# Attention kernel on one core: ScalarE takes the exponentials of the scores ahead of the logarithm of the variances

### What does this kernel compute?

```python
x = iter_norm_whiten(x, gamma0, beta0)          # whitening over all tokens, 16 images of 56 x 56 x 64
t = to_tokens(x)
# window attention: each token sees 16 neighbours on either side, queries = keys = values
u = ln(t)
scores = einsum('bnd,bnwd->bnw', u, windows(u)) * D ** -0.5
out = einsum('bnw,bnwd->bnd', softmax(scores), windows(u))
t = t + ln(out) * gamma1 + beta1
t = t + moe(ln(t))                              # 8 experts, top 2, gelu between two layers
```

### Which lines change?

In ScalarE's order of a step the exponentials of the scores, with their wait on TensorE's scores, move from behind the logarithm and the exponential of the variances to ahead of them. Instructions, operands and semaphores stay as they are.

```diff
--- before.py
+++ after.py
@@ -517,6 +517,12 @@
 
                     wait(act, s_gap, im + 1)
                     a.activation(top[:, 3, :], top[:, 2, :], ACT.Exp).then_inc(s_gexp, 1)
+                if has(2):
+                    q = g - 2
+                    wait(act, s_s, q + 1)
+
+                    a.activation(prob[:, :, :].rearrange("p b q -> p (b q)"),
+                                 p34[0:KEYS].rearrange("p a n -> p (a n)")[:, 0:NB * H * BLK], ACT.Exp, scale=SCALE).then_inc(s_p, 1)
                 lo, hi = norms(has)
                 if lo < hi:
 
@@ -524,12 +530,6 @@
                     a.activation(sm[:, 6, lo:hi, :], sm[:, 4, lo:hi, :], ACT.Ln, scale=1.0 / C).then_inc(s_ln, 1)
                     wait(act, s_ln, g + 1)
                     a.activation(sm[:, 7, lo:hi, :], sm[:, 6, lo:hi, :], ACT.Exp, scale=-0.5).then_inc(s_r, 1)
-                if has(2):
-                    q = g - 2
-                    wait(act, s_s, q + 1)
-
-                    a.activation(prob[:, :, :].rearrange("p b q -> p (b q)"),
-                                 p34[0:KEYS].rearrange("p a n -> p (a n)")[:, 0:NB * H * BLK], ACT.Exp, scale=SCALE).then_inc(s_p, 1)
 
             cur = {}
 
```

### Where does the old version spend its time?

One profiled execution on the slowest core, in us unless ns is written; L12 is line 12 of the kernel. 1 busy time (PEld: TensorE's weight loads), 2 busy tenths in 40 slices (PEclk: granted clock), 3 DMA queues, 4 the chain that ended last, 5 costly groups with the idle time before them and its releaser, 6 DMA issues.

```text
span 1250.5 us, 27348 instructions
## 1 busy us (share of the span) xinstructions
PE 1140.2 (91%) x8766; PEld 793.1 (63%) x8766; DVE 888.6 (71%) x2519; ACT 687.7 (55%) x1239; POOL 209.9 (17%) x230
## 2 busy tenths in 40 slices
PE   7858988888988888889876999999999999999998
PEld 7837777777877777777764455555555555555554
DVE  6934656777676666767687887777777777777775
ACT  0025666665656666666653655555555555555553
POOL 6112333332323333333332000000000000000000
PEclk9958888997888889888885999999999999999999
DMA  9411111111111111111010111111111111121111
GB/s 296 169 23 24 56 46 47 47 45 45 45 45 44 45 44 45 45 44 45 30 45 30 30 48 48 45 50 45 44 44 44 44 48 48 44 51 44 44 44 37
DMA packets 128104, 65.80 MB, mean 53 GB/s; under 512 B 111520, under 2 KB 126112, under 8 KB 127280
## 3 DMA queue, kind: packets, MB, share of 16 engines
q1 hardware_dynamic: 118976, 51.93, 16.1%
q10 hardware_dynamic: 8064, 12.85, 2.7%
q0 software_dynamic: 1008, 0.43, 0.2%
HBM read 39.48 MB, written 25.69 MB: 52 GB/s over the span
## 4 chain that ended last, share of the span: by engine, by line
PE 60%; DVE 19%; ACT 12%; issue 8%; DMA 1%; DVEq 0%; ACTq 0%; SPq 0%; POOL 0%; POOLq 0%
PE p L1115 15%; PE p L1090 14%; PE p L1100 9%; PE p L944 5%; DVE sm L749 4%; PE p L934 4%; DVE st L758 4%; DVE arena L629 3%; PE p L927 3%; ACT xt_s L455 2%; ACT arena L488 2%; ACT sq L494 2%; PE p L942 2%; PE p L1111 2%; PE p L947 2%
## 5 line engine op out<-in xcount | busy, mean ns | idle before, releaser
L554 ACT ACTIVATE arena<-p,b_s 128x896 f32<-128x896 f32 x224 | 224.8, 1005 | 229.4 <-PE p L1090 229.4
L855 DVE TENSOR_TENSOR arena<-arena,p 128x896 f32<-128x896 f32 x224 | 243.7, 1088 | 126.6 <-PE p L1100 123.0
L1115 PE MATMUL p<-arena,w_s 128*64 128x448 f32 x896 | 215.7, 560 | 0.3 <-DVE arena L855 0.3
L749 DVE TENSOR_REDUCE sm<-sq 128x14 f32<-128x896 f32 (+1 forms) x59 | 61.3, 1039 | 161.3 <-ACT sq L494 148.0
L1090 PE MATMUL p<-thl,w_hi 128*128 128x448 f32 x448 | 164.8, 449 | 0.5 <-DVE thl L829 0.5
L1100 PEld LDWEIGHTS p<-arena,selector 128*128 128x128 bf16 x448 | 25.4, 97 | 161.5 <-issue 116.1
L1090 PE MATMUL p<-thl,w_lo 128*128 128x448 f32 x448 | 127.6, 366 | 0.0
L1100 PE MATMUL p<-arena,selector 128*128 128x448 bf16 x448 | 124.4, 359 | 3.4 <-DVE arena L855 2.9
L409 POOL TENSOR_TENSOR yb<-yb,bet 128x448 f32<-128x448 f32 x56 | 59.2, 1056 | 322.4 <-DVE xn_s L791 322.4
L1058 PE MATMUL p<-arena 128*96 128x128 f32 x784 | 106.4, 276 | 0.0
L1058 PEld LDWEIGHTS p<-arena 128*96 128x96 f32 x784 | 100.7, 167 | 3.5
(11 more groups left out here) (179 smaller groups left out, 2081.3 us busy)
## 6 DMA issues: line engine op xcount, KB each, us to landing
tn_spill<-tnt_s ACTq DMA_DIRECT2D x56, 224.0 KB, 2.0
arena<-tn_spill SPq DMA_DIRECT2D x56, 224.0 KB, 3.4
arena<-in_x_dram SPq DMA_DIRECT2D x112, 96.0 KB, 2.1
out_dram<-arena SPq DMA_DIRECT2D x112, 96.0 KB, 1.8
resid<-in_x_dram SPq DMA_DIRECT2D x6, 1568.0 KB, 13.1
resid<-in_x_dram SPq DMA_DIRECT2D x6, 384.0 KB, 7.5
arena<-in_x_dram SPq DMA_DIRECT2D x112, 16.0 KB, 2.0
out_dram<-arena SPq DMA_DIRECT2D x112, 16.0 KB, 1.7
```

What stands on the lines that cost most here:

```text
L554: a.activation(hid[:, j % 2, :].rearrange("p (h n) -> p h n", h=H), (p34 if j % 2 == 0 else p56)[:, :, 0:CH], ACT.Gelu, bias=b1_s[:, j:j + ...
L749: v.tensor_reduce(sm[:, 0, of, :], sq[:, of, :, 0:C], AX.X, ALU.add).then_inc(s_red, 1)
L855: v.tensor_tensor(gated[:, j % 2, :].rearrange("p (h n) -> p h n", h=H), hid[:, j % 2, :].rearrange("p (h n) -> p h n", h=H), p01[:, :, 0: ...
L1115: last = t.matmul(p2[64 * h:64 * h + 64, 0:CH], w2_s[:, j, :], gated[:, j % 2, h * CH:(h + 1) * CH], start=False, stop=(j == 3))
```

### How fast was the old version?

| what | value |
|---|---|
| time, median of 3 (lowest to highest) | 1251.09 us (1249.44 to 1251.91) |
| the profiled execution: its time, its span | 1252.34 us, 1250.5 us |
| mean granted TensorE clock, whole span | 0.919 |
| mean granted TensorE clock, 320 to 700 us | 0.86 |
| busy over the span: PE, DVE, ACT, POOL | 91%, 71%, 55%, 17% |
| busy from 320 to 700 us: PE, DVE, ACT | 327.79, 273.12, 220.94 of 380 us |
| exponentials of the scores (L531) | 56, 895 ns each, starting from 98.5 to 653.2 us |
| TensorE idle before y (L942) | 65.2 us, 63.7 of it until xt_s (L455) was done |

### What did the forecast say?

A loop through ScalarE, TensorE and VectorE bounds the attention stage's 56 steps; about 20 us from full-clock plus 4 us from low-clock steps, about 22 us without filling steps, gives 1229 us, range 1211 to 1245.

### Did it help?

The kernel now needs 3.5% less time.

| | before | after |
|---|---|---|
| time, median | 1251.18 us (1249.44 to 1251.91, 4 runs) | 1207.09 us (1203.77 to 1209.14, 4 runs) |
| ratio after to before | | 0.9647, 95% interval 0.9622 to 0.9672 |
| span of the profiled execution | 1250.5 us | 1206.0 us |
| mean granted TensorE clock, whole span | 0.919 | 0.955 |
| the same, 150 to 550 us | 0.88 | 0.95 |

All of it came in the attention stage: its 55 steps took 47.2 us less in the traces, and what lies behind the last xt_s took 623.0 us before (1250.5 - 627.5) and 625.8 us after. Routing is VectorE's choice of the experts, from about 190 us on a few operations in most steps. A step over 10 us is not always one at the lower clock: of the 12 after the change four ran at 0.99 or 1.00 of full clock, where the loop over images starts anew.

A forecast was written before the change was run, and what follows sets the result against it.

The forecast's parts named there:

- What bounds the stage: Attention stage: a loop through logarithm, xt_s, TensorE's y and VectorE's reductions bounds each step; scores' exponentials stand in it unneeded, 0.80 us.
- The term for full-clock steps: Attention steps with TensorE at full clock: some 35 steps gain 0.57 us each (estimate 0.55 to 0.6), about 20 us.
- The give-back: Product with the probabilities waits for VectorE's t_s, so comes only about 0.14 us earlier against 0.80; the logarithm then waits.
- The term for low-clock steps: Attention steps at the low granted clock: 21 steps gain 0.2 to 0.25 us each, about 4 us in sum.
- the 22 us of the forecast: Whole attention stage: summed gain of full-clock and low-clock steps, about 24 us, about 22 us without the filling steps.
- The gain of a step that stays at the low clock: Attention steps at the low granted clock: each expected about 0.25 us shorter, summed at 0.2 to 0.25 us.
- The risk that the clock would fall further: Low-clock steps: held logarithm delays Newton steps, t_s and product, clock falls further, time near 1257 us; slower given 0.10.

### Why was the prediction wrong in size?

The main cause of the measured gain of 44 us is that two things happened where one was forecast: the loop of every step became shorter, and TensorE, no longer idle 1.3 us before y, kept its full clock in most steps. The second was shown by itself: with four idle-filling matmuls in the old order, which shorten nothing, the kernel took 1225.8 us against 1249.76 us of before on the same chip, 24 us less. The rest, about 20 us, is the shorter loop.

- **What bounds the stage: right.** The prediction read a loop through ScalarE's logarithm, xt_s, TensorE's y and VectorE's reductions, with the exponentials of the scores in it to no use. Putting a copy of about the same length back into that place, with the probabilities still early, made it 1272.1 us, slower than before; putting the exponentials behind xt_s made it 1192.12 us. Place, not earliness, was what counted.
- **The term for full-clock steps, 0.55 to 0.6 us: nearly right, in part by luck.** The prediction took 0.80 us off the loop and let the product with the probabilities, which waits for VectorE's t_s, give back 0.2 to 0.25 us of it in every step. The steps went from 9.46 us to 8.70 and 9.15 us in turn, 8.93 us on average, which is 0.53 us. The give-back was also where it was foreseen: the product waits 16.5 us in sum for t_s, 3.3 us before, and the logarithm waits for the exponentials in many steps. But few steps lie near the average. The short ones gained 0.76 us, with a wait for t_s of 0.14 us, the long ones 0.31 us, with 0.60 us; before routing (VectorE's choice of the experts) begins, the steps gained about 0.8 us. The longer steps began with routing, which the prediction does not name.
- **The term for low-clock steps: the step that failed.** The prediction took 21 steps at the low granted clock, gave them 0.2 to 0.25 us each, and so took for granted that they would stay at that clock. Of the 55 steps from the first to the last xt_s, 33 ran before the change at a mean granted clock under 0.97, and 9 after it. The 55 steps went from 563.0 to 515.8 us. In the old order with four matmuls in the gap they took 539.0 us, with 7 low-clock steps and full-clock steps still of 9.46 us. So about 24 of the 47 us are the clock (563.0 - 539.0), and about 23 us the shorter loop (539.0 - 515.8), near the 22 us of the forecast, which thus had the path and missed the clock. The mean granted clock of the 55 steps was 0.86 before, 0.95 with the four matmuls and 0.94 after the change, so the second part is not the clock's. By the medians of the whole kernel it is 24 and 19 us (1249.76 to 1225.8, and 1225.8 to 1207.09, the last two not measured side by side). The split holds in this order; taken the other way round it may differ by some us.
- **The gain of a step that stays at the low clock: wrong in sign.** Five steps after the change, each just behind a new start of the loop over images, ran at 0.69 to 0.71 of full clock and took 10.95 to 11.70 us; five of before at 0.68 or 0.69 took 10.67 to 10.95 us. In these five the logarithm started 1.1 to 2.5 us after its input was ready, held by exponentials that waited for late scores, as in the rows below, where the input was ready at 275.21 and the logarithm (L530) started at 277.72.
- **The risk that the clock would fall further: it rose.** The prediction's way to a slower kernel was this holding of the logarithm at the low clock. It exists, as the five steps show, and with a copy of the probabilities put ahead of xt_s, which made the path long again, ten steps had it and seven of them took about 12 us or more. But the change closes the gap that let the clock fall, so such steps became rare.

```profile
...
275.04 0.17 DVE L767 SCALAR_TENSOR_TENSOR sm<-sm 128x7 f32<-128x7 f32 x1
...
276.90 0.91 ACT L524 ACTIVATE prob<-p 96x896 f32<-96x896 f32 x1 [2.05 <-PE p L1058]
...
277.72 0.21 ACT L530 ACTIVATE sm<-sm 128x21 f32<-128x21 f32 x1
...
```

The trace of before had offered this: behind a gap of 2.59 us, y's six matmuls took 1.51 us and the step 10.67 us; elsewhere they took 0.83 us and the step 9.46 us. A sum over the steps as they are takes the share of slow ones as fixed, while that share hangs on the very gap which the change shortens. The Trainium skill has the pattern, in the page "TensorE: Matmul & The Clock Gate", section "HAM oscillation — how this bites in real kernels": waits that recur between short groups of matmuls bring the lower clock back again and again. The runs agree in kind, though the page's waits are for transfers and longer than any gap here: gaps before y of 1.29, 0.99, 0.81 and 0.42 us in most full-clock steps, with none, one, two and four matmuls put in, went with 33, 27, 13 and 7 steps at the lower clock.

What stays open: ten of the 12 steps over 10 us that are left after the change lie at the five places, one in seven steps, where the loop over images starts anew: a step of 10.50 to 10.75 us, four of the five at full clock, at whose end TensorE is mostly idle for about 2 us before y, and behind it one of 10.95 to 11.70 us at the lower clock. In every version's trace the step with the new start takes over 10 us. After the change the trace points to VectorE: its reduction (L749) started there after idle time in which it waited for nothing that the profile shows, 13.7 us in the five places (the view of that line: us, times).

```profile
...
  issue: 13.7, 5
...
```

No run took this away. Nor is it settled why a version with the exponentials behind xt_s, in which VectorE also took two of its three routing operations at the end of a step, had shorter full-clock steps (8.71 us) but no shorter time (1191.15 us beside 1192.12 us).

### What carries over to other kernels?

Where an engine's clock depends on its idle gaps, a change to the wait before those gaps has two prices: the path, and the clock of what follows. Count the steps at either level before summing, by their granted clock and not by their length, and ask whether the change alters the count; a few filler matmuls in the old order measure the second price alone. An operation that no later link of the loop needs at once belongs behind the link that everybody waits for, under another engine's work: here behind xt_s (1192.12 us), which is better than ahead of the logarithm (1207.09 us), where it ties two waits together.

### What was not expected of the hardware?

Two operations of VectorE with two inputs in SBUF stretched when they met GpSimd's. A version with the exponentials behind xt_s moved the second and third of a step's routing operations on VectorE to the end of its step, where GpSimd adds as well. There the product with rank (L712), 0.56 us in before and after, took 1.30 us in the median. The view of that line (duration in ns, min/median/max) in before and in that version, then VectorE's and GpSimd's timelines in it:

```profile
...
L712 DVE TENSOR_TENSOR arena<-arena,rank x16: 555/556/560, 209.2 to 702.2; 128x392 f32<-128x392 f32 x16
...
```

```profile
...
L712 DVE TENSOR_TENSOR arena<-arena,rank x16: 559/1295/1324, 197.5 to 640.5; 128x392 f32<-128x392 f32 x16
...
```

```profile
...
406.44 1.32 DVE L712 TENSOR_TENSOR arena<-arena,rank 128x392 f32<-128x392 f32 x1
...
415.62 0.96 DVE L720 TENSOR_TENSOR top<-top 128x49 f32<-128x49 f32 x1
...
```

```profile
...
406.10 1.23 POOL L417 TENSOR_TENSOR t_s<-t_s,yb 128x448 f32<-128x448 f32 x1 [1.06 <-DVE comb L805]
407.30 1.45 POOL L422 TENSOR_TENSOR resid<-t_s,tn_s 128x448 f32 x1
...
415.28 1.23 POOL L417 TENSOR_TENSOR t_s<-t_s,yb 128x448 f32<-128x448 f32 x1 [1.05 <-DVE comb L805]
...
```

L712 was issued at 406.44 while GpSimd's addition ran from 406.10 to 407.33; what remains from there to its end at 407.76 is 0.43 us, a little less than its usual length. A difference of 49 elements (L720), 0.20 us elsewhere, took 0.96 us in the same way. GpSimd's next addition, behind L712, took 1.45 us in place of 1.14. The Trainium skill says, in the page "SBUF — State Buffer", section "SBUF: two separate sides", that a VectorE operation with two SBUF inputs and a GpSimd operation that reads SBUF hold a shared pair of ports one at a time, each for its whole length; these rows agree, but for the 0.13 us by which the rest of L712 falls short of its usual 0.56 us. So VectorE's idle time at the end of a step was not as free as it looked.
